# Two state-space blocks over eight images: scan operands put on separate row groups of TensorE, in two halves of the chunk

## The chip, the cores and the metric

The kernel runs on one core of a Trainium2 chip. The metric is device time in microseconds (us) of one execution; the median of the timed runs is compared. Engines are named as in the profile: PE is TensorE's products, PEld its weight loads, DVE is VectorE, ACT ScalarE, POOL GpSimd, SP SyncE, which here issues all DMAs.

## The reference: what is computed

The input is 8 images of 96 channels and 48 x 48 places. Two blocks follow one another.

The first: a projection to 192 channels and a gate; a 3 x 3 convolution of each channel; SiLU. From the result come, at each place, B and C (16 numbers each) and a step delta = softplus(x W + b) of 192 channels. Then four selective scans, along rows and along columns, both ways, each over 48 steps:

```python
A_bar = jnp.exp(dt[:, :, None] * A)
h = A_bar * h + dt[:, :, None] * Bt[:, None, :] * xt[:, :, None]
y = jnp.einsum('bdn,bn->bd', h, Ct)
```

y + x D of the four directions is merged by a matrix, multiplied with the gate and projected to 96 channels. The second block has the same parts (delta by a matrix of rank 6) with one scan of 2304 steps for each image, then LayerNorm, gate, projection, a 1 x 1 convolution, a normalisation of each image and the residual sum.

## The kernel before

There are seven stages, one block of engine programs each, and they meet at barriers: project (p1), scan by row, scan by column (`scan_block`, tags row and col), `merge_block`, project again (p2), the carried scan (seq) and `norm_block`. Between stages data go through DRAM scratch. A stage goes over 48 chunks of 384 tokens: six for each image, 8 rows of 48 (or 8 columns); in seq a chunk is 48 steps of each of the 8 images, and the state is carried from chunk to chunk. Each engine's program is software-pipelined by hand: `pipeline` calls `body` for each place, and `s.at(lag)` gives the chunk that is `lag` places behind; there is no planner. All order on an engine and on SP's queue is that of the code; semaphores join engines.

Project: SP loads a padded piece of the image. ScalarE copies it three times (`x_var`, L324), shifted by one column, with the 48 columns cut into three strips of 16. TensorE convolves with nine products for each third of the chunk (L286). The tokens of such a third (`sub`) are 8 rows by 16 columns, and everything behind it keeps that order until it is stored. delta, delta times x and B are split into three bfloat16 parts each, which lie in one record of 1296 numbers for each token: three parts (dt, u, B; 400 numbers each) and six copies of parts of B. L232 stores the record with one DMA for each third. ScalarE writes C by row and by column (L307, L309).

Scan: a chunk is 8 sequences of 48 steps, and 128 partitions hold 8 sequences times 16 states. SP loads (L521 to L526) six times u (parts 0, 0, 0, 1, 1, 2) and three times dt, each for 8 sequences, into `rows`, 48 partitions of u and 24 of dt; then B, one DMA for each sequence, on the diagonals of `b_diag`; then C. That is 18 DMAs, double-buffered by chunk, and the load of a chunk waits until TensorE's fills of the chunk two before it are done (L517). The channels are worked in two halves of 96. For each half chunk of channels `fill` makes 12 fills of a two-bank PSUM buffer, in a ring of three: even ones two products with `spread` (L574), which bring dt of 8 steps to all states, odd ones eight products with `b_diag` (L578), one for each step, which make the drive u B:

```python
mm = pe.matmul(bank[:, half, col * HD:(col + 1) * HD], b_diag[par][:, t0 + t, :],
               rows[par][:, t0 + t, ch], start=True, stop=True)
```

All of them use 128 rows of the array; rows that carry nothing are zero in `b_diag` or in `spread`. ScalarE takes the fills out of PSUM (L676 with Exp, L681), in seq VectorE multiplies the dt fills by A first (L723). VectorE runs the recurrence as one scan instruction over 4704 numbers, forth and back (L766; in seq three thirds of one way, L742). TensorE then contracts the states with C, which GpSimd has put on diagonals (`c_diag`, L550): three groups of 32 products in four column tiles for each scan (L591; seq L606). These products stand between the fills: dt fill, drive fill, one group of 32. The forward scan waits until the reduction of the forward scan before it is done. SP stores y (L532), three DMAs for each direction, after the next loads in its program.

Merge and norm load y with one DMA for each third of the chunk (L851, L1077), transpose it, and turn the order of tokens back by row at ScalarE's copies (`by_row`).

## Time and profile before

| what | us |
|---|---|
| median of 3 timed runs | 8048.64 (8044.72 to 8049.98) |
| the profiled execution | 8057.45 |
| its span, first to last instruction | 8055.6 |
| busy: PE, PEld | 6139.5, 4240.7 |
| busy: DVE, ACT, POOL | 6158.6, 4396.3, 3376.9 |

The mean granted clock is 0.869 of full speed. The DMA queues moved 585.50 MB in 1184778 packets, 948849 of them under 512 B. L12 is line 12 of the kernel as printed above. A row of a stretch gives, after its bounds, its length, then for PE, PEld, DVE, ACT and POOL the busy time with the count of instructions, then TensorE's granted clock, the mean busy share of the 16 DMA engines, and GB/s. A row of a group gives count, busy us, mean ns of one, idle time of the engine just before them, and what ended most of it. A row in order of time gives start, length and how many alike are merged in it; "[idle <- releaser]" stands behind a wait. SPq rows are the time that SP spent on issuing, not the transfer.

### The profile page before, as it was taken

What the parts mean: (1) busy time and instruction counts of PE and PEld (TensorE: products, weight loads), DVE (VectorE), ACT (ScalarE), POOL (GpSimd) and SP (SyncE); (2) the same over time, 40 slices, a digit from 0 to 9 for tenths busy, and PEclk for the clock granted to TensorE, in tenths of its full rate; (3) what the DMA queues carried; (4) which work ended last, traced back from release to release, by engine and by line L of the source; (5) the groups of instructions that cost most, each with busy time, mean ns of one, the idle gap of its engine ahead of it and who ended that gap; (6) DMA issues with size and microseconds to landing.
All of it is one profiled execution on the core that took longest, in us unless ns stands there. A gap on an engine that the chain in (4) does not pass through costs nothing. (4 is left out here: it accounts for less than half of the span.)

```text
span 8055.6 us, 173926 instructions
## 1 busy us (share of the span) xinstructions
PE 6139.5 (76%) x70280; PEld 4240.7 (53%) x70280; DVE 6158.6 (76%) x2272; ACT 4396.3 (55%) x5963; POOL 3376.9 (42%) x1460
## 2 busy tenths in 40 slices
PE   9995777777777577777777779989985666666687
PEld 8884555555555355555555545568872333333343
DVE  2334999999999799999999943323337999999754
ACT  6775555555555455555555511137765666666465
POOL 2112977878778488787787710001110000000001
PEclk9997888888888888888888889999997777777798
DMA  3444444444444344444444445523335555555353
GB/s 87 113 114 79 52 51 54 50 51 52 52 51 53 38 50 53 52 53 52 51 53 52 53 121 167 169 83 113 107 109 56 55 55 55 54 56 54 58 130 98
DMA packets 1184778, 585.50 MB, mean 73 GB/s; under 512 B 948849, under 2 KB 1126337, under 8 KB 1181825
## 3 DMA queue, kind: packets, MB, share of 16 engines
q1 hardware_dynamic: 1184128, 575.98, 42.7%
q8 instruction: 513, 8.40, 0.5%
q14 instruction: 137, 1.11, 0.1%
HBM read 363.16 MB, written 212.94 MB: 72 GB/s over the span
## 5 line engine op out<-in xcount | busy, mean ns | idle before, releaser
L766 DVE TENSOR_TENSOR_SCAN row_state<-row_decay,row_drive 128x4704 f32<-128x4704 f32 x192 | 1913.8, 10039 | 67.3 <-ACT row_drive L681 39.4
L766 DVE TENSOR_TENSOR_SCAN col_state<-col_decay,col_drive 128x4704 f32<-128x4704 f32 x192 | 1913.7, 10040 | 65.1 <-ACT col_drive L681 37.0
L550 POOL TENSOR_TENSOR c_diag<-col_c_raw,col_mask 128x96 f32<-128x96 f32 x192 | 1527.5, 7985 | 467.5 <-PE col_p_y L591 352.1
L550 POOL TENSOR_TENSOR c_diag<-row_c_raw,row_mask 128x96 f32<-128x96 f32 x192 | 1523.2, 7962 | 437.7 <-PE row_p_y L591 364.4
L591 PE MATMUL row_p_y<-row_state,c_diag 128*32 128x96 f32 x18432 | 920.6, 353 | 463.3 <-DVE row_state L766 261.1
L591 PE MATMUL col_p_y<-col_state,c_diag 128*32 128x96 f32 x18432 | 922.4, 353 | 455.1 <-DVE col_state L766 279.9
L676 ACT ACTIVATE row_decay<-row_p_fill,row_neg_a 128x768 f32<-128x768 f32 x576 | 558.4, 969 | 916.2 <-PE row_p_fill L574 654.1
L676 ACT ACTIVATE col_decay<-col_p_fill,col_neg_a 128x768 f32<-128x768 f32 x576 | 558.7, 970 | 914.4 <-PE col_p_fill L574 659.0
L742 DVE TENSOR_TENSOR_SCAN seq_inputs<-seq_decay,seq_inputs 128x1568 f32<-128x1568 f32 x288 | 983.7, 3416 | 3.2
L591 PEld LDWEIGHTS row_p_y<-row_state,c_diag 128*32 128x32 f32 x18432 | 638.5, 131 | 588.0 <-DVE row_state L766 270.0
L591 PEld LDWEIGHTS col_p_y<-col_state,c_diag 128*32 128x32 f32 x18432 | 637.7, 131 | 582.2 <-DVE col_state L766 289.0
L286 PE MATMUL p_p_conv<-p_w_conv,p_x_var 96*128 96x192 f32 (+1 forms) x5184 | 864.6, 327 | 20.3 <-DVE p_w_conv L366 20.3
L286 PEld LDWEIGHTS p_p_conv<-p_w_conv,p_x_var 96*128 96x128 f32 (+1 forms) x5184 | 846.3, 191 | 20.8 <-issue 17.6
L681 ACT ACTIVATE seq_inputs<-seq_p_fill 128x768 f32<-128x768 f32 x576 | 498.9, 866 | 376.1 <-PE seq_p_fill L578 292.7
L578 PE MATMUL seq_p_fill<-rows,b_diag 128*128 128x96 bf16 x4608 | 363.1, 234 | 442.1 <-DVE seq_decay L723 440.4
L550 POOL TENSOR_TENSOR c_diag<-seq_c_raw,seq_mask 128x96 f32<-128x96 f32 x192 | 82.8, 459 | 1436.1 <-PE seq_p_y L606 1364.4
L405 POOL TENSOR_TENSOR p_rec<-p_rec,p_zero 128x48 bf16<-128x48 bf16 (+2 forms) x864 | 177.2, 241 | 1199.8 <-DVE p_rec L387 1199.8
L578 PEld LDWEIGHTS seq_p_fill<-rows,b_diag 128*128 128x128 bf16 x4608 | 290.9, 113 | 658.0 <-DVE seq_decay L723 622.6
L684 ACT ACTIVATE seq_decay<-seq_decay 128x768 f32<-128x768 f32 x576 | 526.4, 914 | 172.8 <-DVE seq_decay L723 161.0
L723 DVE TENSOR_TENSOR seq_decay<-seq_p_fill,seq_neg_a 128x768 f32<-128x768 f32 x576 | 520.9, 944 | 46.9 <-PE seq_p_fill L574 33.2
L681 ACT ACTIVATE row_drive<-row_p_fill 128x768 f32<-128x768 f32 x576 | 497.3, 863 | 0.0
L681 ACT ACTIVATE col_drive<-col_p_fill 128x768 f32<-128x768 f32 x576 | 497.2, 863 | 0.0
(126 smaller groups left out, 8074.3 us busy)
## 6 DMA issues: line engine op xcount, KB each, us to landing
rows<-rec_dram SPq DMA_DIRECT2D x1296, 144.0 KB
rec_dram<-p_rec SPq DMA_DIRECT2D x288, 324.0 KB
merge_y_in<-y_dram SPq DMA_DIRECT2D x144, 384.0 KB
xact_dram<-p_x_cm SPq DMA_DIRECT2D x96, 288.0 KB, 6.0
y_dram<-row_y_sb SPq DMA_DIRECT2D x288, 96.0 KB, 2.2
y_dram<-col_y_sb SPq DMA_DIRECT2D x288, 96.0 KB, 2.2
b_diag<-rec_dram SPq DMA_DIRECT2D x1152, 9.0 KB
merge_xact<-xact_dram SPq DMA_DIRECT2D x96, 192.0 KB
```

The costliest lines, as they stand in the source:

```text
L286: mm = pe.matmul(p_conv[:, sub, 0:DI], patch, w_conv[0:rows, tap, :], start=(tap == 0), stop=(tap == TAPS - 1))
L405: c = pool.tensor_tensor(rec[:, k % 3, sub, lo:lo + n_q * NS].rearrange("p (q n) -> p q n", n=NS), rec[:, k % 3, sub, p * REC + 2 * DI:(p ...
L550: c = pool.tensor_tensor(c_diag[k][:, j::4, j * SEQ:(j + 1) * SEQ], c_raw[k][:, j::4].unsqueeze(2).broadcast_to([128, STEPS // 4, SEQ]), m ...
L578: mm = pe.matmul(bank[:, half, col * HD:(col + 1) * HD], b_diag[par][:, t0 + t, :], rows[par][:, t0 + t, ch], start=True, stop=True)
L591: mm = pe.matmul(p_y[d][32 * col:32 * col + 32, one * HD:(one + 1) * HD], c_diag[par][:, t, :], state[d][:, :, 1 + t], start=(j == 0), sto ...
L676: act.activation(place_of(decay[h], n), pieces(p_fill[n % RING]), ACT.Exp, scale=neg_a[:, 0:1]).then_inc(decay_out, 1)
L681: act.activation(place_of(to, n), pieces(p_fill[n % RING]), ACT.Copy).then_inc(drive_out, 1)
L684: act.activation(place_of(decay[h], n), place_of(decay[h], n), ACT.Exp).then_inc(decay_done, 1)
L723: dve.tensor_tensor(dst, src, by, ALU.mult).then_inc(decay_out, 1)
L742: v = dve.tensor_tensor_scan(tile, flat(decay[h][:, third * HD // 3:(third + 1) * HD // 3, :]), tile, 0.0, ALU.mult, ALU.add)
L766: dve.tensor_tensor_scan(flat(state[d][:])[:, way], flat(decay[h][:])[:, way], flat(drive[h][:])[:, way], 0.0, ALU.mult, ALU.add).then_inc ...
```

## The change

What TensorE contracts in a fill no longer fills the array. dt lies in `dt_rows`, one buffer in which the four row groups of 32 partitions hold, of 24 rows each, the two halves of the chunk's 48 steps for the even and for the odd chunk. u and B lie in `u_rows` and `b_diag`, two buffers each, with the first 24 steps on partitions 0 to 47 and the last 24 on 64 to 111. The products read only the 24 or 48 rows that hold something. A fill covers four steps of the first half and four of the second instead of eight in a row; the eight drive products of a fill are the four on the first group of rows and then the four on the second. ScalarE's and VectorE's outputs are placed accordingly. Each load is made in two halves, dt ahead of u: 35 DMAs for a chunk. Only `b_diag` and `c_diag` are cleared at the start.

Tokens stay in raster order: x_var has no strips, a third of a chunk is 128 tokens in a row, and the record, merge's y and norm's y move with one DMA for a chunk. C by column is made from the copy by row. The second project stage stores dt, u and the copies of B part by part into three scratch tensors (seven DMAs), which the carried scan reads. SP waits for `a_ready` ahead of y stores.

```diff
                 sp.wait_ge(lo_done, g + 1)
-                for sub in range(SUBS):
-                    to = scratch["rec"].rearrange("(b k r c) e -> b k r c e", b=IMAGES, k=CHUNKS, r=SEQ)[b, k, :, sub * 16:sub * 16 + 16]
-                    sp.dma_start(to, rec[:, k % 3, sub, :]).then_inc(rec_stored[k % 3], 16)
+
+                def chunk(tokens):
+                    return tokens.rearrange("(b k s p) e -> b k p s e", b=IMAGES, k=CHUNKS, s=SUBS)[b, k]
+
+                if first_block:
+                    sp.dma_start(chunk(scratch["rec"]), rec[:, k % 3]).then_inc(rec_stored[k % 3], 16)
+                else:
+                    sp.dma_start(chunk(scratch["b_seq"]), rec[:, k % 3, :, PARTS * REC:]).then_inc(rec_stored[k % 3], 16)
+                    for part in range(PARTS):
+                        for name, lo in (("dt_seq", 0), ("u_seq", DI)):
+                            sp.dma_start(chunk(scratch[name][part]), rec[:, k % 3, :, part * REC + lo:part * REC + lo + DI]).then_inc(rec_stored[k % 3], 16)
 
...
                 ct = p_sel[0:NS, :, CT]
+                rows = c_rows[:, k % 3, :].rearrange("p (s t) -> p s t", s=SUBS)
+                a = act.activation(rows, ct, ACT.Copy)
                 if first_block:
-                    act.activation(c_cols[:, k % 3, :].rearrange("p (s c r) -> p s c r", s=SUBS, r=SEQ),
-                                   ct.rearrange("p s (r c) -> p s c r", r=SEQ), ACT.Copy)
-                act.activation(c_rows[:, k % 3, :].rearrange("p (r s c) -> p s r c", s=SUBS, r=SEQ),
-                               ct.rearrange("p s (r c) -> p s r c", r=SEQ), ACT.Copy).then_inc(sel_copied, 1)
+                    a.then_inc(c_step, 1)
+                    act.wait_ge(c_step, g + 1)
+                    a = act.activation(c_cols[:, k % 3, :].rearrange("p (c r) -> p r c", r=SEQ),
+                                       c_rows[:, k % 3, :].rearrange("p (r c) -> p r c", r=SEQ), ACT.Copy)
+                a.then_inc(sel_copied, 1)
...
                 for dx in range(3):
-                    a = act.activation(x_var[0:CM, k % 2, dx].rearrange("c s (r w) -> c s r w", w=16),
-                                       xp[:, k % 2, :].rearrange("c (r w) -> c r w", w=PADDED)[:, :, dx:dx + WW].rearrange("c r (s w) -> c s r w", w=16),
-                                       ACT.Copy)
+                    a = act.activation(x_var[0:CM, k % 2, dx].rearrange("c (r w) -> c r w", w=WW),
+                                       xp[:, k % 2, :].rearrange("c (r w) -> c r w", w=PADDED)[:, :, dx:dx + WW], ACT.Copy)
                 a.then_inc(x_cut, 1)
             if at := s.at(3):
...
     y_stored = [sem(f"y_stored{i}") for i in range(2)]
-    LOADS = NCOMBO + PARTS + SEQ + 1
+    LOADS = 2 * (NCOMBO + PARTS + SEQ) + 1
+    HALF = STEPS // 2
+    U_BASE = 64
+
+    def dt_base(par, half):
+        return 32 * par + 64 * half
+
     PER = STEPS // GROUP
     ZEROED = 5
 
-    def tokens(b, k):
-
-        rec = scratch["rec"]
...
-        return tokens(b, k)[:, :, part * REC + lo:part * REC + lo + DI]
-
-    def b_view(b, k, s):
-        return tokens(b, k)[s, :, PARTS * REC:].rearrange("t (q n) -> q t n", q=NCOMBO)
+    def dt_view(b, k, part):
+        if carried:
+            return tokens(scratch["dt_seq"][part], b, k)
+        return tokens(scratch["rec"], b, k)[:, :, part * REC:part * REC + DI]
+
+    def u_view(b, k, part):
+        if carried:
+            return tokens(scratch["u_seq"][part], b, k)
+        return tokens(scratch["rec"], b, k)[:, :, part * REC + DI:part * REC + 2 * DI]
+
+    def b_view(b, k, s, ts):
+        record = tokens(scratch["b_seq"], b, k) if carried else tokens(scratch["rec"], b, k)[:, :, PARTS * REC:]
+        return record[s, ts].rearrange("t (q n) -> q t n", q=NCOMBO)
 
...
                 par, done = k % 2, loaded[k % 2]
-                for q, n_q, _ in B_COPIES:
-                    for part in range(n_q):
-                        sp.dma_start(rows[par][(q + part) * SEQ:(q + part + 1) * SEQ], u_view(b, k, part, DI)).then_inc(done, 16)
-                for part in range(PARTS):
-                    sp.dma_start(rows[par][ROW_DT + part * SEQ:ROW_DT + (part + 1) * SEQ], u_view(b, k, part, 0)).then_inc(done, 16)
-                for s_ in range(SEQ):
-                    sp.dma_start(b_diag[par][s_:ROW_DT:SEQ, :, s_ * NS:(s_ + 1) * NS], b_view(b, k, s_)).then_inc(done, 16)
+                for half in range(2):
+                    ts = slice(half * HALF, (half + 1) * HALF)
+                    for part in range(PARTS):
+                        at_ = dt_base(par, half) + part * SEQ
+                        sp.dma_start(dt_rows[at_:at_ + SEQ], dt_view(b, k, part)[:, ts]).then_inc(done, 16)
+                    for q, n_q, _ in B_COPIES:
+                        for part in range(n_q):
+                            at_ = U_BASE * half + (q + part) * SEQ
+                            sp.dma_start(u_rows[par][at_:at_ + SEQ], u_view(b, k, part)[:, ts]).then_inc(done, 16)
+                    for s_ in range(SEQ):
+                        at_ = U_BASE * half + s_
+                        sp.dma_start(b_diag[par][at_:at_ + NCOMBO * SEQ - SEQ + 1:SEQ, :, s_ * NS:(s_ + 1) * NS], b_view(b, k, s_, ts)).then_inc(done, 16)
                 sp.dma_start(c_raw[par][:], c_view(b, k)).then_inc(done, 16)
             if at := s.at(3):
                 i, k, b = at
                 for d in range(DIRS):
+                    sp.wait_ge(a_ready, 2)
                     sp.wait_ge(y_copied[d], i + 1 if carried else 2 * i + 2)
                     for a in range(SETS):
...
             bank = p_fill[n % RING]
-            t0 = (n // 2) * GROUP
+            t0 = (n // 2) * GROUP // 2
...
                 for half in range(2):
-                    ts = slice(t0 + half * GROUP // 2, t0 + (half + 1) * GROUP // 2)
-                    mm = pe.matmul(bank[:, half, 0:HD * GROUP // 2].rearrange("p (t c) -> p t c", c=HD), spread[:], rows[par][:, ts, ch], start=True, stop=True)
+                    k_rows = slice(dt_base(par, half), dt_base(par, half) + PARTS * SEQ)
+                    mm = pe.matmul(bank[:, half, 0:HD * GROUP // 2].rearrange("p (t c) -> p t c", c=HD), spread[k_rows, :],
+                                   dt_rows[k_rows, t0:t0 + GROUP // 2, ch], start=True, stop=True)
             else:
-                for t in range(GROUP):
-                    half, col = divmod(t, GROUP // 2)
-                    mm = pe.matmul(bank[:, half, col * HD:(col + 1) * HD], b_diag[par][:, t0 + t, :],
-                                   rows[par][:, t0 + t, ch], start=True, stop=True)
+                for half in range(2):
+                    for t in range(GROUP // 2):
+                        k_rows = slice(U_BASE * half, U_BASE * half + NCOMBO * SEQ)
+                        mm = pe.matmul(bank[:, half, t * HD:(t + 1) * HD], b_diag[par][k_rows, t0 + t, :],
+                                       u_rows[par][k_rows, t0 + t, ch], start=True, stop=True)
             mm.then_inc(filled, 1)
...
         def place_of(tile, n):
-            t0 = 1 + (n // 2) * GROUP
-            return tile[:, :, t0:t0 + GROUP].rearrange("p c (g t) -> p c g t", g=2)
+            t0 = (n // 2) * GROUP // 2
+            return tile[:, :, 1:].rearrange("p c (g t) -> p c g t", g=2)[:, :, :, t0:t0 + GROUP // 2]
 
         def copy_y_tile(i, par):
...
             dve.wait_ge(filled, FILLS * q + n + 1)
-            t0 = 1 + (n // 2) * GROUP
+            t0 = (n // 2) * GROUP // 2
             src = p_fill[n % RING][:, :, 0:HD * GROUP // 2].rearrange("p g (t c) -> p c g t", c=HD)
-            dst = decay[h][:, :, t0:t0 + GROUP].rearrange("p c (g t) -> p c g t", g=2)
+            dst = decay[h][:, :, 1:].rearrange("p c (g t) -> p c g t", g=2)[:, :, :, t0:t0 + GROUP // 2]
             by = neg_a[:, h * HD:(h + 1) * HD].unsqueeze(2).unsqueeze(2).broadcast_to([128, HD, 2, GROUP // 2])
             dve.tensor_tensor(dst, src, by, ALU.mult).then_inc(decay_out, 1)
...
-                y_of = scratch["y"].rearrange("(b k r a c) e -> b k a r c e", b=IMAGES, k=CHUNKS, r=SEQ, a=SUBS)
-                for sub in range(SUBS):
-                    sp.dma_start(y_in[:, r, sub, :], y_of[b, k, sub]).then_inc(done, 16)
+                y_of = scratch["y"].rearrange("(b k s p) e -> b k p s e", b=IMAGES, k=CHUNKS, s=SUBS)
+                sp.dma_start(y_in[:, r], y_of[b, k]).then_inc(done, 16)
...
         "rec": dram("rec_dram", (IMAGES * TOK, RECORD), BF16),
+        "dt_seq": dram("dt_seq_dram", (PARTS, IMAGES * TOK, DI), BF16),
+        "u_seq": dram("u_seq_dram", (PARTS, IMAGES * TOK, DI), BF16),
+        "b_seq": dram("b_seq_dram", (IMAGES * TOK, NCOMBO * NS), BF16),
         "c_row": dram("c_row_dram", (IMAGES, CHUNKS, SEQ, NS, STEPS)),
...
-        "rows": operand("rows", [ROWS, STEPS, DI], BF16),
-        "b_diag": operand("b_diag", [ROWS, STEPS, 128], BF16),
+        "dt_rows": operand("dt_rows", [ROWS, STEPS // 2, DI], BF16)[0],
+        "u_rows": operand("u_rows", [ROWS, STEPS // 2, DI], BF16),
+        "b_diag": operand("b_diag", [ROWS, STEPS // 2, 128], BF16),
         "c_diag": operand("c_diag", [128, STEPS, 32], F32),
     }
     with ExitStack() as ctx:
-        project_block(nc, ctx, "p1", True, ins["x"], first, consts, scratch, [t for tiles in operands.values() for t in tiles])
+        project_block(nc, ctx, "p1", True, ins["x"], first, consts, scratch, operands["b_diag"] + operands["c_diag"])
     with ExitStack() as ctx:
...
         "const_mask": np.kron(np.eye(SEQ), np.ones((NS, 1))).astype(np.float32),
-        "const_spread": np.concatenate([np.zeros((ROW_DT, 128))] + [np.kron(np.eye(SEQ), np.ones((1, NS)))] * PARTS
-                                       + [np.zeros((ROWS - ROW_DT - PARTS * SEQ, 128))]).astype(np.float32),
+        "const_spread": np.tile(np.concatenate([np.kron(np.eye(SEQ), np.ones((1, NS)))] * PARTS + [np.zeros((SEQ, 128))]), (4, 1)).astype(np.float32),
     }
     nc = bacc.Bacc("TRN2", target_bir_lowering=False, num_devices=1)
     feed, ins = {}, {}
```

The copies in merge and norm that used `by_row` become plain copies, norm's load of y changes as merge's does, and `x_var`'s tile, memset and patch lose the strips.

## Rows read from the trace of the kernel before

**Rows 1.** Stretches, a stage each: us; PE, PEld, DVE, ACT, POOL busy; clock, DMA share, GB/s

```profile
0.00:713.90 713.90, 664.30 (x4032) 591.89 (x4032) 212.12 (x197) 506.85 (x724) 117.27 (x443) 0.97 0.38 105
713.90:2711.40 1997.50, 1429.40 (x24192) 1011.91 (x24192) 1914.76 (x198) 1043.52 (x1345) 1523.24 (x192) 0.85 0.41 51
...
4706.50:5331.50 625.00, 596.36 (x2400) 341.39 (x2400) 197.12 (x241) 71.36 (x145) 0.08 (x1) 0.98 0.54 161
5331.50:6050.30 718.80, 666.89 (x4036) 593.86 (x4036) 212.58 (x198) 486.42 (x674) 88.63 (x433) 0.96 0.35 103
6050.30:7610.90 1560.60, 1014.38 (x10368) 518.62 (x10368) 1490.19 (x964) 980.37 (x1249) 82.81 (x192) 0.78 0.50 53
```

**Rows 2.** Groups of instructions, costliest first: busy us, mean ns | idle before, releaser

```profile
L766 DVE TENSOR_TENSOR_SCAN row_state<-row_decay,row_drive 128x4704 f32<-128x4704 f32 x192 | 1913.8, 10039 | 67.3 <-ACT row_drive L681 39.4 <-PE row_p_y L591 27.8
...
L742 DVE TENSOR_TENSOR_SCAN seq_inputs<-seq_decay,seq_inputs 128x1568 f32<-128x1568 f32 x288 | 983.7, 3416 | 3.2
...
L578 PE MATMUL row_p_fill<-rows,b_diag 128*128 128x96 bf16 x4608 | 335.8, 224 | 2.5 <-ACT row_decay L676 2.5
...
L578 PEld LDWEIGHTS row_p_fill<-rows,b_diag 128*128 128x128 bf16 x4608 | 304.8, 109 | 112.6 <-issue 51.9 <-ACT row_decay L676 6.2
...
L723 DVE TENSOR_TENSOR seq_decay<-seq_p_fill,seq_neg_a 128x768 f32<-128x768 f32 x576 | 520.9, 944 | 46.9 <-PE seq_p_fill L574 33.2
```

**Rows 3.** TensorE in order of time, in row: start us, us, line, count

```profile
1551.82 0.82 PE L574 MATMUL row_p_fill<-rows,row_spread 128*128 128x384 bf16 x2
...
1554.75 0.50 PE L574 MATMUL row_p_fill<-rows,row_spread 128*128 128x384 bf16 x2
1555.09 0.50 PE L578 MATMUL row_p_fill<-rows,b_diag 128*128 128x96 bf16 x8
1555.52 1.58 PE L591 MATMUL row_p_y<-row_state,c_diag 128*32 128x96 f32 x32
1557.03 0.50 PE L574 MATMUL row_p_fill<-rows,row_spread 128*128 128x384 bf16 x2
```

**Rows 4.** Stretches of rows 3 at either level; granted clock third from the end

```profile
1551.90:1553.90 2.00, 2.00 (x26) 1.52 (x30) 2.00 (x1) 1.22 (x2) 2.00 (x1) 0.50 0.71 72
1554.80:1566.80 12.00, 9.92 (x179) 6.98 (x178) 12.00 (x2) 7.20 (x9) 12.00 (x2) 1.00 0.61 57
```

**Rows 5.** SP's DMA issues in order of time, one chunk of row

```profile
1502.55 8.86 SPq L521 DMA_DIRECT2D rows<-rec_dram  x6
...
1527.65 4.35 SPq L532 DMA_DIRECT2D y_dram<-row_y_sb  x6
```

**Rows 6.** Waits of SP's queue: us in total, times, longest

```profile
SPq L521 <- PE row_p_fill L578: 296.2, 36, 15.7
```

**Rows 7.** One line's instructions: duration ns min/median/max, all scan stages

```profile
L521 SPq DMA_DIRECT2D rows<-rec_dram x864: 277/757/3786, 718.6 to 7524.1; - x173
...
L523 SPq DMA_DIRECT2D rows<-rec_dram x432: 1062/2228/3844, 726.4 to 7532.2; - x144
...
L525 SPq DMA_DIRECT2D b_diag<-rec_dram x1152: 707/752/3770, 734.5 to 7547.0; - x192
```

**Rows 8.** GpSimd in order of time, in row; idle before in brackets

```profile
1534.45 33.17 POOL L550 TENSOR_TENSOR c_diag<-row_c_raw,row_mask 128x96 f32<-128x96 f32 x4 [6.74 <-PE row_p_y L591]
```

**Rows 9.** The first seam in order of time: SP, then VectorE

```profile
697.72 7.73 SPq L232 DMA_DIRECT2D rec_dram<-p_rec  x6
...
718.57 7.81 SPq L521 DMA_DIRECT2D rows<-rec_dram  x6
...
759.45 9.96 DVE L766 TENSOR_TENSOR_SCAN row_state<-row_decay,row_drive 128x4704 f32<-128x4704 f32 x1 [39.37 <-ACT row_drive L681]
```

**Rows 10.** TensorE's waits: us in total, times, longest

```profile
PE norm_p_tr L1125 <- DMA norm_y_in<-y_seq_dram: 40.3, 9, 6.2
...
PE merge_p_g L872 <- DMA merge_xs<-in_x: 28.9, 2, 24.6
```

**Rows 11.** DMA issues: line, count, KB each, median us to landing

```profile
norm_x_gate<-x_mid_dram SPq DMA_DIRECT2D x8, 937.5 KB, 6.6
```

50 lines of the change are left out of this document (22 added, 28 removed).

## The prediction

> **What bounds the kernel now.** I read the stretches first: one row for each stage, with the busy time of every engine [rows 1]. The reader is to see two kinds of stage behind one another. The two project stages and merge are TensorE's: 664 of 714 us, 667 of 719 and 596 of 625, and what is missing lies at their ends. The three scan stages are VectorE's: 1915 of 1997.5 us in row (col is the same to 3 us) and 1490 of 1561 in seq, where TensorE has 568 and 546 us to spare. The groups of instructions [rows 2] say what VectorE does: 192 scans of 10.04 us in row with 67 us idle in all, and in seq 288 scans of 3.42 us and 576 products of 0.94 us. So the change, which lies in what TensorE multiplies and how its operands arrive, touches some 5550 us of scan stages only if it makes VectorE wait, and can give something back only at the seams and in norm, which I read by TensorE's waits [rows 10]. The views of TensorE at work [rows 3, 4] and of SP's queue [rows 5 to 7] then say how near each of the two is to making VectorE wait.
>
> **The scan stages' TensorE.** A unit of work there is two dt products, eight drive products and 32 products of the reduction. At the granted clock 1.00 (2.4 GHz) one unit takes 1557.03 - 1554.75 = 2.28 us, the eight drive products 1555.52 - 1555.09 = 0.43 of it; at 0.50 (1.2 GHz) the unit takes 1554.75 - 1551.82 = 2.93 [rows 3, 4]. Three units must fit beside one scan of 10.04 us, so a unit may take 3.35: 1.07 or 0.42 us are free. The change keeps the number of products; 24 or 48 rows of the array work instead of 128. That the two dt products of a unit can run side by side is worth at most half of the 1555.09 - 1554.75 = 0.34 us that they take, 0.17. That dt, drive and reduction products now use three shapes of the array instead of two adds one change of shape. No row shows one alone; it costs no less than nothing and no more than the whole drive stretch that ends in one now, 0.43. I take 0.2, about the middle, and set it against the 0.17: a unit stays near 2.3 and 3.0 us. Both are under 3.35, so VectorE sees nothing: 0 us. If the cover goes (2.93 + 0.43 = 3.36 at the low level all the time), three units are 10.08 and each of the 384 scans of row and col waits 0.04 us, 15 us in all.
>
> By the Trainium skill, TensorE: Matmul & The Clock Gate, Part 3, a weight load overlaps running products only when it goes to another row group. Four drive products of one group in a row would then pay load and product one after the other, 8 x (0.109 + 0.224) = 2.7 us instead of 0.43 with the durations of rows 2, and the unit would be 4.5 us. The trace disagrees already: today's eight pairs all use the same full set of rows, and they follow each other in 0.43 / 8 = 0.054 us, less than one load.
>
> **Order of the output.** A fill now holds four steps of each half of the chunk, so ScalarE and VectorE write runs of 4 floats instead of 8. ScalarE is busy for 1044 of row's 1997 us [rows 1], so I cost its part at 0. VectorE writes this way in seq alone; bounds 0 and, if each of the 576 products took a tenth more, 54 us. I take 0: the counts of elements and of dimensions stay.
>
> **SP's queue in the scan stages.** This is the nearest edge. For each chunk SP issues 18 loads and, in row and col, 6 stores; it then waits for TensorE's fills, 296.2 us in 36 waits, 8.2 each [rows 6]. Four scans are 40.15 us, so SP's cycle is 31.9. The change issues 35 loads. The spread of the issues' durations gives their cost [rows 7]: a 144 KB request takes 0.28 us at the least, while the dt requests, which come behind six others, wait for one ahead of them and take 2.23. A request for b takes 0.71 to 0.75 when nothing blocks it; with the gaps between instructions I use 0.85. The row of six u requests, 8.86 us, is four short ones and two that wait [rows 5], so I let four requests fit into the queue. One pass now is then 2.5 us until data moves, nine requests at 2.23, and the last four b requests: 2.5 + 20.1 + 3.4 = 26.0. Afterwards each half pass has nine requests of half the bytes, 1.12 each, and again four b requests that nothing hides: 2 x (2.5 + 10.0 + 3.4) = 31.9. The cycle grows by 5.9 to 37.8 us, inside 40.15: VectorE waits 0 us. The bounds: nothing, if the queue's room goes by rows and not by requests; and 20 us more, if half a request drains no faster than a whole one. I take 5.9, because bytes and rows are halved. Behind these requests stand SP's stores, the load of c_raw and the next chunk's loads. The later landing of c_raw reaches GpSimd, whose build of c_diag takes 33.2 us and has lain idle for 6.7 before, until TensorE released it [rows 8]; that slack is used up and not passed.
>
> In seq the part-by-part scratch makes one run of 9216 B out of 24 rows of 384 B. A load in runs of 10000 B brings 937.5 KB in 6.6 us [rows 11], at which pace 72 KB need 0.5 us; I take 0.7. A pass is then 2 x (2.5 + 9 x 0.7 + 3.4) = 24.4 us, against a chunk of 1561 / 48 = 32.5: hidden.
>
> **Seams and norm, on the path.** (1) End of the first project stage: the last six record stores take 7.7 us to issue, and they end 13.1 us before row's first load [rows 9]. Two requests replace the six: gain 0 to 7, I take 4. (2) Row starts with a pass that nothing covers, from 718.57 to the first scan at 759.45 [rows 9]. It grows by 5.9 (bounds 0 and 20): +6, less 1 for the last request, which lands sooner as it is smaller: +5, and +5 in col. (3) Merge waits 28.9 us in two places for its first loads [rows 10], of which y_in goes from three requests to one: gain 0 to 8, I take 5. (4) The second project stage stores seven pieces for each chunk. Six stores of 96 KB issue in 4.35 us with nothing waiting [rows 5], 0.73 each, so 144 KB need at most 1.1. All transfers of that stage now fill 0.35 of 719 / 48 = 15.0 us a chunk [rows 1], 5.2; 6 x 1.1 + 0.6 for the half piece + 5.2 = 12.4: hidden. Its last chunk ends later: +2. (5) Seq's first pass, 24.4 for 26.0: -2. (6) Norm: nine waits for y_in, 40.3 us [rows 10]. Three requests become one; three such requests of a row of stores take 0.73 each, so 1.5 us are saved for each wait, and the rest is what lies ahead of them in the queue. Bounds 0 and 40; 9 x 1.5 = 13. The other edits (plain order of the copies, c_cols from c_rows behind one more wait, a smaller memset) lie on ScalarE, with 507 of 714 us busy, and GpSimd, beside TensorE's conv products: 0, and some us if TensorE ever waited for them.
>
> Sum: -4 + 5 + 5 - 5 + 2 - 2 - 13 = -12 us. The profiled execution took 8057.45 us (span 8055.6 and 1.85 around it), which gives 8045; it is 8.8 above the median of the three timed runs, 8048.64, so I forecast 8037 for the median.
>
> **Rivals.** *SP falls behind* (slower). Place: the loads of row and col. It decides when the added issue passes 8.2 us a chunk; each us beyond costs 96. For it: the cycle is then 37.8 of 40.15 by a sum with two assumed halves, and seventeen requests are new. Against it: bytes do not grow, and a chunk is fetched while the one before it is filled. At 10.5 us more it costs 2.3 x 96 = 221: 8270. *Drive products go one after the other* (slower), the rule above: 3 x 4.5 - 10.04 = 3.5 us for each of 384 scans, 1340 us: 9389. *The pieces of the second project stage choke it* (slower): if stores with rows of 384 B go at the loads' 2.23 us, 6 x 2.23 + 0.6 + 5.2 = 19.2 against 15.0, 48 x 4.2 = 202: 8251. *The waits go almost whole* (faster): 33 of norm's 40.3, 8 of merge, 6 of the first seam, the starts still +5 each: -37 and the two small terms, 8012. *The row groups do not run side by side at all*: TensorE is no faster, and the time is the forecast's, as VectorE sets the pace.
>
> **How the numbers follow.** Forecast 0.55, whole waits 0.20, SP behind 0.14, pieces 0.06, drive products 0.05. A difference of 0.2%, 16 us, is about what a measurement of this kernel can tell from no change. The forecast's own range is 8017 to 8057; about a third of it lies more than 16 us below the time before. Faster: 0.20 + 0.17 = 0.37. Slower: 0.25 and 0.02 of the forecast, 0.27. Same: 0.36. The range of 8 in 10 leaves out the dear ends of the slow cases and the far end of the fast one: 8000 to 8095.
>
> **What would show it.** Right: scans of 10.04 us with some 67 us idle in row and col; units near 2.3 us; SP still waiting for fills, 2 to 3 us a chunk; norm's waits for y_in near 27 us; the first scan of row some 5 us later after its loads begin. Wrong: VectorE waiting for fills or reductions in the middle of row, drive stretches over 1 us, SP never waiting, or a project stage whose chunks no longer follow TensorE.

## The result and the profile after

The changed kernel takes 7978.5 us (median of 4 runs, 7964.13 to 7987.93) beside 8049.31 for the kernel before (4 runs, 8044.72 to 8053.86): ratio 0.9911, 95% interval 0.9893 to 0.9928, some 71 us less. The forecast was 8037 us in a range of 8000 to 8095, so the result lies below the range. The profiled execution has a span of 7962.3 us, 93.3 less than before.

Stretches of the changed kernel, cut as in [rows 1] where a stage's first DMA is issued (columns as there):

```profile
0.00:708.80 708.80, 664.44 (x4032) 592.01 (x4032) 212.24 (x197) 527.51 (x724) 96.74 (x441) 0.98 0.33 105
708.80:2674.50 1965.70, 1285.21 (x24192) 839.98 (x24192) 1915.58 (x198) 1100.86 (x1345) 1672.89 (x192) 0.82 0.35 51
...
4641.60:5256.30 614.70, 595.77 (x2400) 340.50 (x2400) 197.60 (x242) 71.36 (x145) 0.10 (x1) 0.98 0.51 164
5256.30:5968.80 712.50, 666.16 (x4036) 593.09 (x4036) 212.29 (x197) 484.71 (x674) 88.62 (x432) 0.96 0.38 101
5968.80:7519.80 1551.00, 855.67 (x10368) 361.81 (x10368) 1489.08 (x967) 1030.77 (x1249) 92.36 (x192) 0.71 0.32 54
```

Row is 31.8 us shorter and VectorE's busy time in it is the same 1915: what went is time in which VectorE stood still. The groups that answer to [rows 2], columns as there:

```profile
L798 DVE TENSOR_TENSOR_SCAN row_state<-row_decay,row_drive 128x4704 f32<-128x4704 f32 x192 | 1914.6, 10048 | 34.7 <-ACT row_drive L713 34.3 <-PE row_p_y L623 0.4
...
L755 DVE TENSOR_TENSOR seq_decay<-seq_p_fill,seq_neg_a 128x768 f32<-128x768 f32 x576 | 521.6, 947 | 37.7 <-PE seq_p_fill L604 25.0
...
L610 PE MATMUL row_p_fill<-u_rows,b_diag 48*128 48x96 bf16 x4608 | 235.2, 229 | 3.2 <-ACT row_decay L708 3.2
...
L610 PEld LDWEIGHTS row_p_fill<-u_rows,b_diag 48*128 48x128 bf16 x4608 | 138.8, 104 | 139.8 <-issue 133.0 <-ACT row_decay L708 6.8
```

A row scan takes 10048 ns (10039 before), but the idle time is 34.7 us instead of 67.3: the part ahead of the first scan, 34.3, is left, and the 27.8 us of waits for TensorE's reduction are 0.4. TensorE's weight loads into 48 rows are busy for 138.8 us instead of 304.8. VectorE's writes in runs of 4 floats cost next to nothing (947 ns for 944).

TensorE in order of time, in row, the unit of [rows 3], and two stretches of it at either clock:

```profile
1578.96 0.50 PE L604 MATMUL row_p_fill<-dt_rows,row_spread 24*128 24x384 bf16 x2
1579.39 0.51 PE L610 MATMUL row_p_fill<-u_rows,b_diag 48*128 48x96 bf16 x8
1579.84 1.60 PE L623 MATMUL row_p_y<-row_state,c_diag 128*32 128x96 f32 x32
1581.37 0.36 PE L604 MATMUL row_p_fill<-dt_rows,row_spread 24*128 24x384 bf16 x2
1581.66 0.35 PE L610 MATMUL row_p_fill<-u_rows,b_diag 48*128 48x96 bf16 x8
1581.95 1.57 PE L623 MATMUL row_p_y<-row_state,c_diag 128*32 128x96 f32 x32
1583.45 0.34 PE L604 MATMUL row_p_fill<-dt_rows,row_spread 24*128 24x384 bf16 x2
```

```profile
1579.00:1581.00 2.00, 2.00 (x42) 1.49 (x42) 2.00 (x1) 1.50 (x3) 2.00 (x1) 0.50 0.67 82
1581.50:1585.20 3.70, 2.58 (x52) 1.51 (x50) 3.70 (x1) 2.00 (x3) 3.70 (x1) 1.00 0.46 50
```

At 1.00 (2.4 GHz) a unit takes 1583.45 - 1581.37 = 2.08 us for 2.28 before, its drive stretch 0.29 for 0.43; at 0.50 (1.2 GHz) 1581.37 - 1578.96 = 2.41 for 2.93. SP at the first seam, as in [rows 9], in order of time:

```profile
698.60 3.56 SPq L236 DMA_DIRECT2D rec_dram<-p_rec  x2
708.84 0.36 SPq L530 DMA_DIRECT2D row_spread_f<-in_const_spread  x1
...
713.42 1.09 SPq L547 DMA_DIRECT2D dt_rows<-rec_dram  x3
714.56 3.21 SPq L551 DMA_DIRECT2D u_rows<-rec_dram  x6
717.81 7.69 SPq L554 DMA_DIRECT2D b_diag<-rec_dram  x8
...
736.57 0.47 SPq L555 DMA_DIRECT2D row_c_raw<-c_row_dram  x1
```

One pass of 35 requests is issued in 737.04 - 713.42 = 23.6 us; 18 took 28.8. And SP's wait of [rows 6]:

```profile
SPq L547 <- PE row_p_fill L610: 300.7, 36, 10.8
```

SP waits 8.4 us a chunk, 8.2 before, so its work on a chunk got no longer.

The following table puts all kernels side by side: lengths in us in each one's profiled execution, worked out from the first and last instruction of each part. "p1 to row" is from the first project stage's last product to row's first scan; row, col and seq run from first to last scan; merge runs from col's last scan to merge's last product, norm from seq's last scan to the end. What is not shown (the two project stages) differs by under 3 us. The ratio is that of the timed runs to those of the kernel before on the same chip.

| kernel | ratio, interval | p1 to row | row | row to col | col | merge | p2 to seq | seq | norm | span |
|---|---|---|---|---|---|---|---|---|---|---|
| before | | 73.2 | 1941.7 | 53.2 | 1941.8 | 630.7 | 73.5 | 1500.1 | 459.4 | 8055.6 |
| changed | 0.9911, 0.9893-0.9928 | 62.5 | 1915.1 | 52.4 | 1914.8 | 620.1 | 62.6 | 1495.9 | 458.2 | 7962.3 |
| halves only | 0.9937, 0.9918-0.9956 | 68.9 | 1920.5 | 51.1 | 1923.2 | 627.3 | 69.0 | 1500.7 | 464.7 | 8008.2 |
| b first | 0.9936, 0.9920-0.9953 | 71.7 | 1915.8 | 53.9 | 1914.9 | 629.2 | 75.3 | 1502.7 | 465.6 | 8010.4 |
| half the turns | 0.9951, 0.9935-0.9968 | 70.6 | 1922.3 | 53.3 | 1923.7 | 632.8 | 71.1 | 1501.0 | 453.1 | 8008.4 |
| raster only | 0.9971, 0.9961-0.9981 | 66.1 | 1940.0 | 53.4 | 1947.1 | 619.5 | 66.0 | 1499.8 | 469.5 | 8043.2 |
| raster, halves | 0.9919, 0.9892-0.9946 | 63.4 | 1922.7 | 51.9 | 1923.2 | 620.0 | 61.9 | 1499.8 | 456.3 | 7981.5 |
| raster, b first | 0.9911, 0.9896-0.9926 | 67.6 | 1915.2 | 56.6 | 1914.8 | 618.4 | 65.5 | 1499.8 | 456.9 | 7977.6 |
| no scratch by parts | 0.9903, 0.9886-0.9919 | 62.4 | 1917.8 | 51.1 | 1917.1 | 618.8 | 61.6 | 1498.3 | 458.6 | 7968.0 |
| full-array drive | 0.9921, 0.9897-0.9944 | 63.1 | 1918.7 | 51.9 | 1921.2 | 618.3 | 63.4 | 1497.1 | 451.4 | 7967.7 |
| alternating groups | 0.9894, 0.9877-0.9910 | 62.7 | 1916.0 | 51.0 | 1915.9 | 619.8 | 63.2 | 1496.1 | 461.3 | 7968.6 |
| two queues | 0.9895, 0.9879-0.9912 | 56.9 | 1917.1 | 45.9 | 1918.1 | 621.2 | 59.7 | 1495.8 | 461.3 | 7958.6 |
| changed, again | 0.9899, 0.9884-0.9914 | 63.4 | 1916.8 | 50.7 | 1916.0 | 618.7 | 63.7 | 1495.9 | 460.8 | 7969.3 |
| combined | 0.9850, 0.9836-0.9863 | 55.4 | 1914.8 | 42.4 | 1914.8 | 619.7 | 55.6 | 1495.8 | 464.2 | 7946.0 |

So of the 93 us between the two spans, 53.7 were won inside row and col (26.6 and 27.0), 10.7 and 10.9 at the starts of row and seq, 10.6 in merge, 4.2 in seq, 1.3 in norm. Norm lies between 451 and 470 us in kernels with the same code for it: nothing is read from it below. Two traces of the changed kernel differ by 7.0 us in the span, 3.0 of it in row and col.

### The profile page after: what moved, and what is told of

The parts are those of the page before. It is cut to its first block and busy times, and to the rows that moved or that the text cites. A ratio compares the mean times of both kernels' runs of the same rounds, so it can differ in the third digit from the quotient of the medians.

```text
span 7962.3 us, 179308 instructions
## 1 busy us (share of the span) xinstructions
PE 5699.4 (72%) x70280; PEld 3743.9 (47%) x70280; DVE 6159.5 (77%) x2272; ACT 4582.2 (58%) x5963; POOL 3860.5 (48%) x1458
## 3 DMA queue, kind: packets, MB, share of 16 engines
q1 hardware_dynamic: 1156096, 574.29, 36.3%
## 5 line engine op out<-in xcount | busy, mean ns | idle before, releaser
L798 DVE TENSOR_TENSOR_SCAN col_state<-col_decay,col_drive 128x4704 f32<-128x4704 f32 x192 | 1914.8, 10049 | 36.1 <-ACT col_drive L713 36.1
L798 DVE TENSOR_TENSOR_SCAN row_state<-row_decay,row_drive 128x4704 f32<-128x4704 f32 x192 | 1914.6, 10048 | 34.7 <-ACT row_drive L713 34.3
L580 POOL TENSOR_TENSOR c_diag<-col_c_raw,col_mask 128x96 f32<-128x96 f32 x192 | 1872.3, 9789 | 104.7 <-DMA col_c_raw<-c_col_dram 104.7
L580 POOL TENSOR_TENSOR c_diag<-row_c_raw,row_mask 128x96 f32<-128x96 f32 x192 | 1672.9, 8743 | 250.3 <-PE row_p_y L623 192.4
L708 ACT ACTIVATE col_decay<-col_p_fill,col_neg_a 128x768 f32<-128x768 f32 x576 | 599.2, 1040 | 827.1 <-PE col_p_fill L604 479.9
L708 ACT ACTIVATE row_decay<-row_p_fill,row_neg_a 128x768 f32<-128x768 f32 x576 | 598.2, 1038 | 827.4 <-PE row_p_fill L604 465.3
L295 PEld LDWEIGHTS p_p_conv<-p_w_conv,p_x_var 96*128 96x128 f32 (+1 forms) x5184 | 845.3, 190 | 20.7 <-issue 17.4
L713 ACT ACTIVATE seq_inputs<-seq_p_fill 128x768 f32<-128x768 f32 x576 | 527.4, 916 | 309.8 <-DVE seq_inputs L774 158.7
L716 ACT ACTIVATE seq_decay<-seq_decay 128x768 f32<-128x768 f32 x576 | 556.7, 966 | 178.2 <-DVE seq_decay L755 169.7
L610 PE MATMUL seq_p_fill<-u_rows,b_diag 48*128 48x96 bf16 x4608 | 248.0, 238 | 554.5 <-DVE seq_decay L755 554.5
L713 ACT ACTIVATE col_drive<-col_p_fill 128x768 f32<-128x768 f32 x576 | 532.6, 925 | 0.0
L713 ACT ACTIVATE row_drive<-row_p_fill 128x768 f32<-128x768 f32 x576 | 531.6, 923 | 0.0
L610 PEld LDWEIGHTS seq_p_fill<-u_rows,b_diag 48*128 48x128 bf16 x4608 | 145.9, 108 | 720.1 <-DVE seq_decay L755 688.5
```

The source lines that it names most:

```text
L295: mm = pe.matmul(p_conv[:, sub, 0:DI], patch, w_conv[0:rows, tap, :], start=(tap == 0), stop=(tap == TAPS - 1))
L580: c = pool.tensor_tensor(c_diag[k][:, j::4, j * SEQ:(j + 1) * SEQ], c_raw[k][:, j::4].unsqueeze(2).broadcast_to([128, STEPS // 4, SEQ]), m ...
L610: mm = pe.matmul(bank[:, half, t * HD:(t + 1) * HD], b_diag[par][k_rows, t0 + t, :], u_rows[par][k_rows, t0 + t, ch], start=True, stop=True)
L708: act.activation(place_of(decay[h], n), pieces(p_fill[n % RING]), ACT.Exp, scale=neg_a[:, 0:1]).then_inc(decay_out, 1)
L713: act.activation(place_of(to, n), pieces(p_fill[n % RING]), ACT.Copy).then_inc(drive_out, 1)
L716: act.activation(place_of(decay[h], n), place_of(decay[h], n), ACT.Exp).then_inc(decay_done, 1)
```

## The experiments

**Where VectorE's waits came from.** TensorE in order of time in row of the kernel before, at one of the places where VectorE waits:

```profile
1054.53 1.59 PE L591 MATMUL row_p_y<-row_state,c_diag 128*32 128x96 f32 x32
1059.19 0.82 PE L574 MATMUL row_p_fill<-rows,row_spread 128*128 128x384 bf16 x2 [3.07 <-issue]
1059.80 0.85 PE L578 MATMUL row_p_fill<-rows,b_diag 128*128 128x96 bf16 x8
1060.58 0.37 PE L591 MATMUL row_p_y<-row_state,c_diag 128*32 128x96 f32 x1
1067.82 1.59 PE L591 MATMUL row_p_y<-row_state,c_diag 128*32 128x96 f32 x31 [6.87 <-issue]
```

```profile
1049.78 20.03 DVE L766 TENSOR_TENSOR_SCAN row_state<-row_decay,row_drive 128x4704 f32<-128x4704 f32 x2
1074.94 9.96 DVE L766 TENSOR_TENSOR_SCAN row_state<-row_decay,row_drive 128x4704 f32<-128x4704 f32 x1 [5.13 <-PE row_p_y L591]
```

```profile
1054.67 8.36 SPq L521 DMA_DIRECT2D rows<-rec_dram  x6
1063.08 6.08 SPq L523 DMA_DIRECT2D rows<-rec_dram  x3
```

TensorE stops twice, 3.07 and 6.87 us, with "issue" as the releaser: nothing that the profile shows held it. Such a pair comes every 80 us, once a turn of its loop of two chunks, and in row the second stop always comes after one product of 32, at the same instruction of the loop; in three turns of four it lasts 1.2 to 2.2 us, in each fourth 5.8 to 7.0, and there VectorE waits, here 5.13 us. In col each fourth turn is long too, with 4.4 to 5.1 us in its first stop and 2.6 to 6.7 in its second. VectorE's waits behind these eleven long turns make 50.3 of its 55.8 us in row and col. At the same time SP has the large u and dt requests in the queue. Two theories could explain why the waits went. *Catch-up*: the stops are as before, and TensorE's shorter unit absorbs them. *Stop*: the second stop is the loading of TensorE's next instructions, which waits behind the large requests, and it got shorter.

The trace holds the packets that load instructions, in a queue of their own. The first line below is that queue in the whole execution: 513 packets, 8.40 MB, so 16 KB each, and its share of the time of 16 DMA engines. The others are the DMA queues from 1060.95 to 1064.00, the first 3 us of the second stop, and from 1064.00 to 1067.82, its rest:

```profile
q8 instruction: 513, 8.40, 0.5%
...
q1 hardware_dynamic: 570, 0.22, 66.8%
...
q1 hardware_dynamic: 626, 0.24, 62.6%
q8 instruction: 1, 0.02, 3.3%
```

Ten of these packets come in each turn of TensorE's loop in row and col. One starts as the first stop begins, here at 1055.93. The next starts 3.1 to 3.6 us later in the short turns of row, and 7.0 to 8.2 us later in the five long ones: here at 1064.01, and it takes 2.00 us. After the second stop TensorE goes on 1.2 to 1.9 us after the end of this packet, in short turns and long ones. So the second stop is the wait for this packet, and a long stop is a packet that started late. What made it late is for the runs to say.

**Halves only** on the kernel before:

```diff
-for q, n_q, _ in B_COPIES: ...    # u, dt, b of the chunk, 48 steps each
+for half in range(2):
+    ts = slice(half * HALF, (half + 1) * HALF)
+    for q, n_q, _ in B_COPIES: ...    # u, dt, b of 24 steps each
```

> The kernel before with one edit: each load of a scan chunk is issued in two halves of 24 steps (35 requests instead of 18); products, layout and order stay. Two theories for the 54 us that VectorE no longer waits inside row and col in the changed kernel (27.8 and 28.0 us before, 0.4 and 0 after). Catch-up theory: TensorE's unit of work got shorter (2.28 to about 2.07 us at clock 1.00) by the split over row groups, so its stops for instructions at the turn of its loop no longer reach VectorE; then this kernel, whose products are as before, keeps the waits, 20 to 28 us in each of row and col, and the long second stop of every fourth turn (6.1 to 6.9 us). Stop theory: smaller requests let the instruction fetch through sooner; then the long stops fall to about 3 us, the waits to under 8 us, and row and col are 20 us shorter each. On the queue: the first pass of row took 28.8 us to issue before and 23.6 in the changed kernel; if the size of the requests does that, it is 23 to 25 here, and if the part of the array that they fill does it, 28 or more.

Measured: 51 us less (8064.94 x (1 - 0.9937)). VectorE's waits, us in total, times, longest:

```profile
DVE col_state L769 <- PE col_p_y L594: 9.4, 6, 1.9
...
DVE row_state L769 <- PE row_p_y L594: 6.3, 5, 1.8
```

```profile
1056.26 0.37 PE L594 MATMUL row_p_y<-row_state,c_diag 128*32 128x96 f32 x1
1059.68 1.61 PE L594 MATMUL row_p_y<-row_state,c_diag 128*32 128x96 f32 x31 [3.05 <-issue]
```

The stop is 3.05 us, the second instruction packet of this turn starts 5.09 us after the first instead of 8.08, and VectorE's waits fall from 55.8 to 15.7, with the old products. The stop theory holds for 40 of the 54 us; catch-up, as a theory of all of it, falls. The first pass takes 24.6 us to issue, 28.8 before and 23.6 in the changed kernel: the size of the requests shortens it, not where they land.

**b first** on the kernel before, requests whole:

```diff
+for s_ in range(SEQ): sp.dma_start(b_diag...)     # moved ahead of u and dt
 for q, n_q, _ in B_COPIES: ...
-for s_ in range(SEQ): sp.dma_start(b_diag...)
```

> The kernel before with one edit: in each pass of loads the eight small requests for b go first, then the six for u and the three for dt, all whole as before. TensorE turns its loop some 4 us after the pass begins, and its second stop for instructions follows within 2 us of the turn; with b first, the b requests take some 7 us to issue, so the large requests are not yet in the queue then. If the instruction load waits behind the large requests that are queued ahead of it, the long stops of every fourth turn (6.1 to 6.9 us) fall to 3 us or less without any halving, VectorE waits under 10 us in each of row and col (27.8 and 28.0 before), and the kernel is about 40 us faster than before. If the number or size of requests is what counts and not their place, the long stops and 25 us of waits in each stage stay and the time is before's to 10 us.

Measured: 52 us less. TensorE at the same turn, SP's requests beside it, VectorE's waits:

```profile
1056.59 0.82 PE L574 MATMUL row_p_fill<-rows,row_spread 128*128 128x384 bf16 x2 [2.88 <-issue]
1057.20 0.85 PE L578 MATMUL row_p_fill<-rows,b_diag 128*128 128x96 bf16 x8
1057.98 0.37 PE L591 MATMUL row_p_y<-row_state,c_diag 128*32 128x96 f32 x1
1059.89 1.60 PE L591 MATMUL row_p_y<-row_state,c_diag 128*32 128x96 f32 x31 [1.54 <-issue]
```

```profile
1052.29 6.80 SPq L520 DMA_DIRECT2D b_diag<-rec_dram  x8
1059.13 7.43 SPq L523 DMA_DIRECT2D rows<-rec_dram  x6
```

```profile
DVE row_state L766 <- PE row_p_y L591: 1.1, 2, 0.8
```

The stop is 1.54 us; only b requests had gone out when it began at 1058.35, and the second instruction packet starts 3.58 us after the first. VectorE's waits are 1.1 us in row and none in col, although nothing was made smaller or faster. What decides is which requests are in the queue at the turn.

**Half the turns**, on the kernel before: TensorE's loop of row and col holds four chunks.

```diff
-pipeline(pe, step, 4, TILES // 2, 2)
+pipeline(pe, lambda s: step(Twice(s)), 8, TILES // 4, 2)   # place % 4, 2 * trip + place // 4
```

> The kernel before with one edit: in row and col TensorE's loop holds four chunks in a turn instead of two, so it turns half as often; products, requests and their order stay. If the stops come from loading TensorE's instructions at the turn of its loop, the pairs of stops come once in 16 scans instead of 8, and VectorE's waits (27.8 and 28.0 us before, at scans 32 apart) fall by about half in row and col together, 15 to 35 us of the 56, unless the longer loop makes more of its turns meet the large requests. If the stops follow the chunks and their data and not TensorE's loop, they stay at the same scans, 32 apart, with 25 us or more in each stage.

Measured: ratio 0.9951, 39 us less. VectorE's waits:

```profile
DVE col_state L780 <- PE col_p_y L591: 9.5, 3, 4.0
DVE row_state L780 <- PE row_p_y L591: 7.9, 3, 4.0
```

17.4 us instead of 55.8, and the long ones are now 64 scans apart (63 and 127 in row; 47, 111 and 175 in col) instead of 32: again at each fourth turn. The stops belong to TensorE's loop, not to the chunks' data.

That it is each fourth turn in both kernels follows from the instruction packets. Numbered from 0 in the trace, the late ones of the kernel before are 44, 84, 124, 164 and 204 in row and 268 to 468 in steps of 40 in col, with ten packets a turn; here a turn takes 18, and the late ones are 76 and 148 in row, 268, 340 and 412 in col. All leave 4 when divided by 8, and so does, in each of the fourteen traces of the table, every second packet of a turn that starts over 4.2 us behind the first. Ten and 18 packets a turn both come back to the same place of eight after four turns. Why this place meets the requests is not shown: the trace does not say which DMA engine moved a packet.

**Raster only**: the new project, merge and norm stages with the scan stages and the scratch of before.

> The changed project, merge and norm stages (raster order, one store for each record, one load for each y) with the scan stages and the scratch of the kernel before. It holds the terms of the first seam, merge and norm: the end of the first project stage 5.5 us shorter, merge's start and its second wait 5.7 and 4.8, norm 1 to 2, so some 17 us less than before, if these come from the raster order alone; row and col as before, with 27 to 28 us of VectorE's waits for the reduction each, on the catch-up theory and on the stop theory alike, as neither products nor scan loads change. Rival: the order of the records' stores or of the project stage acts on row and col too, and their waits fall.

Measured: 23 us less. In its trace the start of row is 7.1 us shorter, merge 11.1, the start of seq 7.6; row and col together are 3.6 longer, about as much as two traces of the changed kernel differ by (3.0). **Raster and halves** together, without row groups and without the scratch by parts:

> The raster order's stages and the halved requests together, with the products on the whole array, the step order and the scratch of the kernel before: what is left out of the change is the row groups and the part-by-part scratch. If those two give nothing, the time is that of the changed kernel, some 73 us less than before; VectorE's waits for the reduction 5 to 10 us in each of row and col. If the row groups matter in their own right, it is 12 to 25 us slower than the changed kernel.

Measured: 0.9919; its span is 19 us above the changed kernel's, 16 of it in row and col, where VectorE waits 18.1 us for the reduction. By the ratios, 0.9919 beside 0.9911 and 0.9899, no difference can be told. **Raster and b first**:

> The raster order's stages on whole requests with b first, products on the whole array, and the scratch, the requests' number and the step order of the kernel before: of the change only the raster order is in it. If the gain of the scan stages came from what lies in the queue at TensorE's turn and from nothing else, row and col take 1915 to 1917 us each and the kernel is within 8 us of the changed one; if the row groups or the halves gave something that this lacks, it is over 15 us slower than the changed kernel.

Measured: 0.9911 beside 0.9899 for the changed kernel run along with it (intervals that overlap); the spans differ by 8.4 us, and row and col take 1915.2 and 1914.8. No second instruction packet is late in it. Raster order and another order of 18 requests give all that the change gives in row and col; what they lack beside the changed kernel's other trace is 11.9 us at the three starts and 3.9 in seq, while row, col and norm are 6.7 shorter.

**Row groups.** The changed kernel with each drive product on all 128 rows of the array:

```diff
-b_diag[par][k_rows, t0 + t, :], u_rows[par][k_rows, t0 + t, ch]
+b_diag[par][:, t0 + t, :], u_rows[par][:, t0 + t, ch]
```

> The changed kernel with each drive product taken over all 128 rows of the array instead of the 48 rows of one group (the products then add up both halves of the chunk, so the output is another; the loads, their order and the count of products stay). Catch-up theory: the drive stretch goes from 0.28 back to 0.43 us at clock 1.00 and the unit from about 2.07 to 2.2 or 2.3; TensorE's stops reach VectorE again, 10 to 28 us of waits in each of row and col, and the time rises by 20 to 55 us. Stop theory: the stops stay at about 3 us and VectorE's waits in row and col under 3 us; the time is the changed kernel's to 5 us.

Its output is not the reference's, as each product adds up both halves of the chunk; `u_rows` is cleared at the start too. Measured: 0.9921, VectorE's waits in row and col:

```profile
DVE col_state L797 <- PE col_p_y L622: 7.2, 5, 2.3
...
DVE row_state L797 <- PE row_p_y L622: 4.5, 4, 2.2
```

11.7 us instead of 0.4: between the two expectations. With the stops that the halves leave, the shorter drive stretch is worth 8 to 11 us of waits (the changed kernel's other trace has 4.1 us); the timed runs cannot tell it from nothing. **Alternating groups**, the eight products from one group and the other in turn:

> The changed kernel with the eight drive products of a fill taken from the two row groups in turn instead of four of one and then four of the other. If products of two groups run side by side, the drive stretch falls from 0.28 us towards 0.2 at clock 1.00 and the unit from 2.07 to about 2.0; if not, it stays. VectorE sets the pace of the scan stages either way and waits under 1 us in row and col already, so the time is the changed kernel's to 8 us. Rival: changing the group at each product costs a weight load each time, 0.1 us, the stretch is 0.6 us or more, and the waits of row and col come back.

Measured: 0.9894. TensorE in order of time:

```profile
1582.68 0.33 PE L604 MATMUL row_p_fill<-dt_rows,row_spread 24*128 24x384 bf16 x2
1582.94 0.34 PE L610 MATMUL row_p_fill<-u_rows,b_diag 48*128 48x96 bf16 x8
1583.22 1.59 PE L623 MATMUL row_p_y<-row_state,c_diag 128*32 128x96 f32 x32
```

The drive stretch is 1583.22 - 1582.94 = 0.28 us, beside 0.29 with four and four. The order of the two groups makes no difference. **No scratch by parts**, the changed kernel with one record store in both project stages:

> The changed kernel with the part-by-part scratch undone: the second project stage stores one record per chunk as the first does, and seq loads its parts out of the record, in runs of 384 bytes. If the scratch is worth what the last stages gained beside raster order, seq's first pass grows from 34.4 us (first load to first scan) to 36 to 41, and seq's body by 0 to 4 us: 3 to 10 us slower than the changed kernel. Rival: the seven stores cost the second project stage as much as the loads save, and the time is the changed kernel's to 3 us.

Measured: 0.9903, seq 2.4 us longer, its start 1.0 shorter. Seq's first load to first scan takes 36.3 us instead of 34.4, but that load comes 2.9 us sooner behind the second project stage. The rival holds: the scratch gives nothing that can be told here.

**The starts.** How much of them is SP's issue? **Two queues**, on the changed kernel:

```diff
+act.dma_start(spread_f[:], consts["spread"])...    # constants, moved from sp
+load_half(act, 0, 0, 0, loaded[0], 1)              # second half of chunk 0
 act.wait_ge(c_loaded, 16 * (2 + SEQ))
```

> The changed kernel with one edit at the start of each scan stage: the ten requests for the constants (4.5 us of SP's issues ahead of the first load) and the second half of the first chunk's loads go out on ScalarE's queue, which idles there. If the start of a scan stage is bound by SP's issues (23.6 us for the first pass in row), the first load goes out 4.5 us sooner and the first scan comes 8 to 14 us sooner in each of the three stages: 25 to 40 us less than the changed kernel. If the transfers themselves bind it, only the 4.5 us are won, 10 to 14 us in all.

Measured: starts 5.6, 6.5 and 3.0 us shorter, 15 in all, 2 and 3 given back in row and col: 0.9895, no gain that the medians show. This is near the second expectation. In row the first chunk's last request is issued 19.5 us after the stage's first instead of 28.2, 8.7 sooner, but TensorE's first product comes only 5.6 sooner: 4.6 us behind that issue instead of 1.5. So SP's issue is a part of a start, and about 4.6 us of it are the ten requests for the constants. **Combined**, with the requests shared evenly, and b ahead of dt and u in row and col, run beside **the changed kernel again**:

> The changed kernel with the start of each scan stage shared between two queues (the constants, the second half's dt and u and four of its b requests on ScalarE's; the rest on SP's) and, from the second chunk on, b ahead of dt and u in row and col. The two queues gave 5.6, 6.5 and 3.0 us at the three starts when ScalarE's had all of the second half; with four requests moved back some 2 us more each. With row and col at 1915 us it is 15 to 25 us faster than the changed kernel; if the earlier start is given back inside the stages, as 2 and 3 us were, 8 to 12.

> The changed kernel itself, run beside the two that follow so that they can be compared with it on one chip. Some 70 us less than before, VectorE's waits for the reduction under 3 us in each of row and col.

Measured: 7941.24 us (5 runs) beside 7976.04 (4 runs), ratios 0.9850 (0.9836 to 0.9863) and 0.9899 (0.9884 to 0.9914). Against the changed kernel beside it, the three starts are 8.0, 8.3 and 8.1 us shorter, row and col 2.0 and 1.2; the spans differ by 23, as expected, and the medians by 35, more than expected. VectorE's waits, where no line for the reduction is left:

```profile
DVE col_state L814 <- ACT col_drive L729: 14.4, 1, 14.4
DVE row_state L814 <- ACT row_drive L729: 14.3, 1, 14.3
```

This version is faster than both kernels, the one before and the changed one.

## Why the prediction was wrong

The sum was -12 us; the traces say -93 and the timed runs -71. By its own steps:

1. *The scan stages' TensorE, 0 us: the step that failed.* Measured -53.7. The sum set three units at their steady pace (2.28 or 2.93 us) against one scan and concluded that VectorE sees nothing. But [rows 2] carried 27.8 us of VectorE's waits for TensorE's reduction in row alone, which a steady 8.8 us of 10.04 cannot make. They belonged to something that was not in the sum: the stops at the turn of TensorE's loop, in TensorE's waits under "issue". The loads were costed as SP's time only, never as traffic ahead of TensorE's instructions. Halves only, b first and half the turns show it, and the times of the instruction packets agree. The prediction named "VectorE waiting for fills or reductions in the middle of row" as a sign of being wrong; the kernel before already had it.
2. *The unit itself.* 2.08 and 2.41 for the forecast 2.3 and 3.0: the third shape of the array, set at +0.2, costs nothing that is seen, the dt products gained 0.05, and the drive products 0.14 instead of nothing. The row groups make TensorE faster, but with VectorE as the bound they count only where TensorE catches up after a stop.
3. *SP's cycle, +5.9 us a chunk.* Measured: none, SP's wait is 300.7 us for 296.2. The bound "nothing" of the prediction was the right one, and the first eight issues of a pass take 0.34 us each where four took 0.7 to 0.8 before. The nine half requests of a pass were set at 2.5 + 10.0 us; they issue in 1.09 + 3.21 = 4.3, and the b requests' 7.7 us then run beside the transfers.
4. *Starts of row and col, +5 each.* Wrong in sign, from the same term: first load to first scan is 35.8 us for 40.9 in row (-5.1) and 37.6 for 38.5 in col (-0.9). *End of the first project stage, -4*: -5.5, the right place and near in size. *Merge, -5*: the right place, half its size: -10.6, since the second wait went too. *End of the second project stage, +2*: -4.3; its six large stores issue in 0.5 us each where up to 1.1 was allowed. *Seq's first pass, -2*: -6.6, of which the scratch by parts, the reason that was given, makes 1.9.
5. *Norm, -13*: -1.3 in the stage. TensorE's waits for y_in, 40.3 us in [rows 10], stayed near what they were, 45.9 us in raster only, which has the same single request; so the number of requests is not what they end on. The row of the changed kernel:

```profile
PE norm_p_tr L1146 <- DMA norm_y_in<-y_seq_dram: 33.4, 8, 6.8
```

6. *The rivals.* Neither SP, nor the second project stage's pieces, nor serial drive products came. "The waits go almost whole" had the right sign, but its waits were merge's, norm's and the seam's; row's and col's own were in none. Of the signs that were named, 67 us idle in row, some 27 us for y_in, units near 2.3 us, SP's wait of 2 to 3 us a chunk and a first scan 5 us later failed; the scans of 10.04 us and the project stages that follow TensorE held.

By the Trainium skill, TensorE: Matmul & The Clock Gate, Part 3, loads overlap running products only in another row group. The trace does not bear that out here: four products of one group and four of the other take 0.29 us, and products that change group each time 0.28.

What stays open: why the instruction packet at one place of eight is the late one. The trace shows when it starts, not what stood ahead of it on its DMA engine. By the Trainium skill, DMA: Bandwidth & Descriptors, Queues, rings and completion order, a DMA engine drains a whole packet of one queue before it turns to the next; the stops of 6.87, 3.05 and 1.54 us behind whole, half and b requests are in the order that this would give. That a stop ends with the packet is shown, and that the requests in the queue make the packet late; that turn-taking on one engine is how, is argued. Nor was it tried why GpSimd's builds in col take 9.79 us instead of 7.99 (8.56 in the changed kernel's other trace); TensorE waits 162 us for them there and VectorE none.

## What to carry to other kernels

An engine that is slack on average can still set the bound's pace at one place: take the bound engine's waits apart by releaser, and find for each, by its period, what comes at that time. A stop under "issue" once a turn of the engine's loop, with an instruction packet that starts late, is the loading of instructions; the period alone does not say it, as stops of 2 to 3 us under "issue" also come every 40 us in row, between the turns, most of them with no instruction packet near. Then look at what stands in the DMA queue at that turn: moving small requests ahead of large ones gave 52 us without any other edit. And the start of a stage that loads by many requests is in part the issuing engine's time. The Trainium skill, DMA: Bandwidth & Descriptors, Rules for kernel authors, says that a second issuing engine saves issue time and no bandwidth. The starts agree with it: 8.7 us less issue at row's start brought the first product 5.6 us forward, and with the requests shared evenly each start is some 8 us shorter.

## What the runs showed of the hardware

A queue that took four requests of 144 KB before it made SP wait takes some eight of half the size: in row's first pass the first four whole ones are issued in 0.67 to 0.79 us each and the fifth in 2.20, the first eight halves in 0.33 to 0.34 and the ninth in 1.29. The nine half requests of a pass are issued in 4.3 us, where the nine whole ones took 15.8. The loading of TensorE's instructions at a loop's turn, shown in row with a stop of 6.87 us when such requests had just gone out and 1.54 without, was not expected at all. TensorE's mean granted clock fell from 0.869 to 0.839 as its busy time fell from 6139.5 to 5699.4 us: in the stretches of row shown above, the unit after a wait runs at 0.50 (1.2 GHz) and the next at 1.00 (2.4 GHz).
